# Input normalisation of a four-layer graph network moved into the first edge pass, and edge-scatter shares set anew

## What was changed

The statistics and the normalisation leave the prologue. On VectorE the statistics now stand before set 2 of the first pass, the normalisation before set 3; ScalarE has its parts at sets 1 and 2. TensorE waits for `h_aug` before the first family's sums. x is loaded after the edge lists. A path that is not taken here gets the same work in a block of its own. `UNTIL` is set anew: the six stages get 186, 29, 58, 30, 58 and 37 tiles in place of 188, 40, 65, 35, 65 and 48, and the MLP pass 402 in place of 359.

```diff
                 def _(sp):
-                    by_rows(sp, x[:], D["x"].rearrange("(p c) f -> p c f", c=C), x_in)
                     by_rows(sp, t_src.bitcast(I32), D["dst_t"], tdst_in)
                     by_rows(sp, t_i, D["src_t"], tsrc_in)
                     by_rows(sp, t_low, D["weight_t"], tw_in)
+                    by_rows(sp, x[:], D["x"].rearrange("(p c) f -> p c f", c=C), x_in)
...
                 def _(act):
-                    root(act, var_ready, std_ready, 0)
+                    act.wait_ge(x_in, 32)
                     act.wait_ge(aug_ready, 1)
-                    normalize_relu_act(act, scale_ready, h_ready)
...
                     link = linker(dve, steps)
-                    dve.wait_ge(x_in, 32)
-                    statistics(dve, link, lambda c: x[:, c, :], var_ready, std_ready, 0)
-                    dve.wait_ge(aug_ready, 1)
-                    normalize_relu(link, NORM_SCALE, False, scale_ready, h_ready)
                     dve.wait_ge(tdst_in, 32)
...
+                        input_link = linker(dve, input_steps)
                         for s in range(SETS + 3 * FAMILY):
+                            if s == 2:
+                                statistics(dve, input_link, lambda c: x[:, c, :], var_ready, std_ready, 0)
+                            if s == 3:
+                                normalize_relu(input_link, NORM_SCALE, False, scale_ready, h_ready)
...
+                            if family == 0 and part == 0:
+                                pe.wait_ge(h_ready, 2)
...
                             family, k = divmod(s, FAMILY)
+                            if s == 1:
+                                root(act, var_ready, std_ready, 0)
+                            if s == 2:
+                                normalize_relu_act(act, scale_ready, h_ready)
...
-        UNTIL = (188, 228, 293, 328, 393, 441)
+        UNTIL = (186, 215, 273, 303, 361, 398)
```

More of the change, by code:

```diff
@@ L595, in split_weights @@
             nc.vector.tensor_copy(low_pair[:], twice(t_low))
-        with signals("s_x", "s_loads", "s_zero", "s_const", "s_steps", "s_var", "s_std", "s_h", "s_w0",
-                     "s_bad", "s_spread", "s_scale", "s_tdst", "s_tsrc", "s_tw",
+        with signals("s_x", "s_loads", "s_zero", "s_const", "s_steps", "s_w0",
+                     "s_bad", "s_spread", "s_tdst", "s_tsrc", "s_tw",
                      "s_tdstf", "s_first", "s_most", "s_mostt", "s_all", "s_alls", "s_aug", "s_abs", "s_bound",
                      "s_power", "s_turned") as S:
-            (x_in, loaded, zeroed, consts, steps, var_ready, std_ready, h_ready, w0_zero,
-             bad_ready, spread_ready, scale_ready, tdst_in, tsrc_in, tw_in,
+            (x_in, loaded, zeroed, consts, steps, w0_zero,
+             bad_ready, spread_ready, tdst_in, tsrc_in, tw_in,
              tdstf_ready, first_taken, most_ready, most_turned, all_ready, all_spread, aug_ready) = S[:-4]
@@ L984, in _, with general_input @@
                         nc.vector.tensor_copy(pair_i[:], pair_r[:])
+        def general_input():
+            with signals("s_step", "s_var", "s_std", "s_scale", "s_h") as S:
+                steps, var_ready, std_ready, scale_ready, h_ready = S
+                with nc.Block() as block:
+                    @block.scalar
+                    def _(act):
+                        root(act, var_ready, std_ready, 0)
+                        normalize_relu_act(act, scale_ready, h_ready)
+                    @block.vector
+                    def _(dve):
+                        link = linker(dve, steps)
+                        statistics(dve, link, lambda c: x[:, c, :], var_ready, std_ready, 0)
+                        normalize_relu(link, NORM_SCALE, False, scale_ready, h_ready)
         def general_setup():
@@ L1045, in weigh_and_count @@
                                               "s_prefixr", "s_prefixt", "s_over", "s_overs", "s_homestep", "s_homes",
-                                              "s_lows") as S:
+                                              "s_lows", "s_istep", "s_ivar", "s_istd", "s_iscale", "s_ih") as S:
                 hots_ready, fed, taken, summed, added, spare_ready, plain_ready = *S[0:5], *S[7:9]
@@ L1049, in weigh_and_count @@
                 (sums_taken, rank_steps, prefixed, prefix_ready, prefix_taken, over_ready, over_spread, home_steps,
-                 homes_ready, lows_ready) = S[9:19]
+                 homes_ready, lows_ready, input_steps, var_ready, std_ready, scale_ready, h_ready) = S[9:24]
                 def ring(name, n, shape, dt):
@@ L2249, in program @@
         with nc.Else():
+            general_input()
             general_setup()
```

## The program it belongs to

```python
edge_index = jnp.stack([src, dst])
h = jnp.maximum(_layernorm(x, axis=-1), 0.0)
x = x + _L0_gnn_ref(h, edge_index, edge_weight, ...)   # h@W, segment_sum(h[src]*w), layernorm
h = jnp.maximum(_layernorm(x, axis=-1), 0.0)
x = x + _L1_gnn_ref(h, edge_index, ...)                # two degree-normalised layers with tanh
h = jnp.maximum(_layernorm(x, axis=-1), 0.0)
x = x + _L2_gnn_ref(h, edge_index, edge_attr_32, ...)  # gated MLP on every edge, update MLP
h = jnp.maximum(_layernorm(x, axis=-1), 0.0)
x = x + _L3_gnn_ref(h, edge_attr_96, ...)              # segment_sum(h[src]*bases), MLP
return x
```

## Baseline

| | |
|---|---|
| median of 3 runs | 2090.72 us |
| profiled execution: time / span | 2090.39 us / 2088.7 us |
| PE busy | 1719.2 us (82%) |
| DVE busy | 1531.2 us (73%) |
| ACT busy | 807.5 us (39%) |
| POOL busy | 1054.9 us (51%) |
| scatter instruction (L1035) | x800, mean 1180 ns |

### One profiled run, no edit

One profiled execution on the slowest core, in us unless ns is written; L12 is line 12 of the kernel. 1 busy time (PEld: TensorE's weight loads), 2 busy tenths in 40 slices (PEclk: granted clock), 3 DMA queues, 4 the chain that ended last, 5 costly groups with the idle time before them and its releaser, 6 DMA issues. The chain is left out here.

```text
span 2088.7 us, 50937 instructions
## 1 busy us (share of the span) xinstructions
PE 1719.2 (82%) x18502; PEld 1559.8 (75%) x18502; DVE 1531.2 (73%) x3762; ACT 807.5 (39%) x1694; POOL 1054.9 (51%) x997
## 2 busy tenths in 40 slices
PE   0699999999619638823699999999999739999996
PEld 0488888888519538823588888888888539999995
DVE  7978889797443352352588888888888459999992
ACT  1477777777120020003466656566565220000001
POOL 2218888888577486656777777777400200000000
PEclk9999999999759858956799999999999759999996
DMA  2657787877429457712899999999864009999980
GB/s 68 254 225 262 291 294 279 307 274 281 196 62 377 160 204 281 267 38 89 283 288 280 290 297 277 292 280 289 242 195 146 0 19 377 393 375 386 383 319 26
DMA packets 154635, 503.72 MB, mean 241 GB/s; under 512 B 32531, under 2 KB 32531, under 8 KB 142986
## 3 DMA queue, kind: packets, MB, share of 16 engines
q1 hardware_dynamic: 114084, 329.77, 46.3%
q0 software_dynamic: 32368, 106.55, 14.6%
q10 hardware_dynamic: 7920, 64.00, 7.8%
HBM read 341.59 MB, written 158.62 MB: 239 GB/s over the span
## 5 line engine op out<-in xcount | busy, mean ns | idle before, releaser
L1035 POOL DMA_INDIRECT slots<-row_stage,rows_i x800 | 944.0, 1180 | 274.0 <-issue 226.2
L1989 ACT ACTIVATE m_both<-ps,unpower 128x1536 f32<-128x1536 f32 x147 | 226.6, 1542 | 52.8 <-PE ps L1920 52.7
L1933 PE MATMUL ps<-t,m_both 128*97 128x80 f32 x2350 | 235.3, 253 | 2.3 <-DVE t L2044 2.3
L1266 PE MATMUL ps<-hot_cd,hot_src 125*128 125x300 f16 (+2 forms) x800 | 221.9, 277 | 13.3 <-DVE hot_low L1133 12.6
L2135 PE MATMUL ps<-p_hot,p_msg 128*96 128x80 f32 x2350 | 228.7, 250 | 3.1 <-DVE p_msg L2172 2.9
L1933 PEld LDWEIGHTS ps<-t,m_both 128*97 128x97 f32 x2350 | 213.8, 166 | 11.8 <-DVE t L2044 2.4
L1270 PE MATMUL ps<-hot_cd,hot_low 125*128 125x300 f16 (+2 forms) x800 | 221.2, 277 | 0.0
L1268 PE MATMUL ps<-hot_cd,hot_high 125*128 125x300 f16 (+2 forms) x800 | 221.2, 277 | 0.0
L1920 PE MATMUL ps<-store,m_sel 125*128 125x192 f16 x2350 | 220.7, 247 | 0.0
L1395 PE MATMUL ps<-step_blocks,store 125*96 125x200 f16 x2000 | 178.6, 250 | 47.7 <-PEq L314 41.5
L2135 PEld LDWEIGHTS ps<-p_hot,p_msg 128*96 128x96 f32 x2350 | 212.1, 165 | 4.5 <-issue 3.4
(11 more groups left out here) (272 smaller groups left out, 2740.6 us busy)
## 6 DMA issues: line engine op xcount, KB each, us to landing
slots<-clear SPq DMA_DIRECT2D x147, 520.0 KB, 5.1
pairs<-slots SPq DMA_DIRECT2D x108, 520.0 KB, 6.5
row_stage<-in_edge_rows POOLq DMA_DIRECT2D x46, 1105.0 KB
m_rows<-slots SPq DMA_DIRECT2D x93, 520.0 KB
p_rows<-slots SPq DMA_DIRECT2D x93, 520.0 KB, 6.3
m_src<-src_rows SPq DMA_DIRECT2D x147, 256.0 KB
p_src<-src_rows SPq DMA_DIRECT2D x147, 256.0 KB
step_blocks<-blocks ACTq DMA_DIRECT2D x30, 1250.0 KB, 9.1
```

The source lines that it names most:

```text
L1035: pool.indirect_dma_start(slots, bass.IndirectOffsetOnAxis(ap=rows_i[:, j:j + 1], axis=0), row_stage[s % 2][:, k, :], None).then_inc(scatt ...
L1266: pe.matmul(window(bank), hot_src[r][:, k, :], cells, start=(k == COVER[0]), stop=(k == COVER[-1]))
L1933: mm = pe.matmul(ps[0:F1, SCATTER_BANK + s % 2, 0:WIN_PART], both[i % 3][:, k, 0, :], hot[i % 3][:, k, :], start=(c == 0), stop=(c == C - 1))
L1989: nc.scalar.activation(both[i % 3][:].rearrange("p (q g) b f -> p q (g b) f", g=2)[:, :, :, 0:F], ps[:, 0:Q, 0:4 * F].rearrange("p q (g f) ...
```

## A guess before measuring

VectorE was taken to bound the prologue and early first pass, PE the pass from 93 us and the MLP pass, GpSimd's scatter the tails; 2090.7 - 2 - 34 + 1 = 2055 us, range 2046 to 2067.

## Measured

Faster: a run takes 1.6% less time than it did.

The kernel takes 2057.89 us, median of 4 runs (2055.19 to 2059.77), against 2091.4 us before (4 runs): a ratio of 0.9838, 95% interval 0.9821 to 0.9855, or 34 us less. The profiled execution took 2055.19 us with a span of 2053.6 us, 35.1 us less than the span before. PE is busy for 1723.6 us, DVE 1529.3, ACT 808.9, POOL 1069.1, each within 15 us of before: no work has gone, waiting has.

A forecast was written before the change was run, and what follows sets the result against it.

The forecast's parts named there:

- The tails: Three tails where GpSimd's scatter ends last: 27 tiles fewer at 1.27 us each, nearly all counting, -34 us.
- the other engines end just ahead of the new ends: Three tails: other engines end just before GpSimd's new ends, VectorE at 971.0 us against 972 in the last.
- The prologue: Before the first pass: with x loaded last, VectorE's index chain starts at about 6.5 us, 15.5 us earlier.
- Paid in full: First pass, sets 2 and 3: VectorE is always busy, so the moved 13.6 us come back whole; net with prologue -2 us.
- The MLP pass: 402 scatter tiles end 578 us into a 658 us pass, before the last loads; longer overlap costs about 1 us.
- The danger named: MLP pass catches up with the scatter: at 1.7 us a tile, some 80 us wait, about 2130 us; slower 0.04.

## Looking back

### Why the prediction was right, and where its steps missed

**The main cause.** Three tails between the passes ended with GpSimd alone at work on its scatter, and the change takes 27 scatter tiles out of them. In the traces they shrank by 13.1, 4.9 and 15.5 us, 33.5 of the 35.1 us by which the span fell. With the new shares alone the kernel took 0.9858 (0.983 to 0.9886) of the time before, with the move of the normalisation alone 0.9978 (0.996 to 0.9996), and with both 0.9838. The predicted 2055 us, 2046 to 2067, held the measured 2057.89. That the sum came so close is in part luck: the prologue gave 3.8 us less than forecast, the first pass cost 6.2 us less, and 2.4 us came on top in stages that the prediction did not count.

**The tails, -34 us forecast, -33.5 in the trace.** 27 tiles at 0.97 us and 0.30 us of issue make 34.3 us, and that held in sum. Stage by stage it did less well: 11 tiles gave 13.1 us in the first tail and 15.5 in the last (14.0 forecast), and the middle gave 4.9 us for 5 tiles (6.4 forecast). With the same 35 tiles the middle took 60.8 and 57.2 us in two traces, and with the same 30 tiles 55.9 and 53.5. Some scatters there take 2.2 to 4.3 us, five of them in the first and three in the second of the traces with 35 tiles, so that stage is uncertain by some 3 us. That "the other engines end just ahead of the new ends" was wrong for two of the tails, where ScalarE, the last of them, ends 3.6 and 7.4 us ahead of GpSimd's last scatter. It had been read only in the last one, where VectorE and GpSimd now end together, at 950.36 and 950.35 us. With 14, 15 and 15 tiles less again the tails took 50.5, 45.7 and 71.0 us in place of 59.2, 55.9 and 74.0, and the kernel 2031.88 us: all three are still paced by the scatter after the change. Even the last one is, since the next stage starts 3.9 us behind GpSimd's last scatter, and started 0.6 us behind VectorE's last instruction once GpSimd had ended earlier.

**The prologue, -15.5 us forecast, -11.7 measured.** The forecast was that VectorE works out the keys 15.5 us earlier and at the old pace. This term was mis-sized. VectorE took up the sources at 6.55 us, as forecast, 16.2 us earlier than before. But it then met GpSimd's clearing of two buffers: a scaling took 2.46 us in place of 0.58, four offsets 2.98 in place of 1.07. With the clearing held back until these were done they took 0.58 and 1.08 us, and a conversion behind them 2.46 in place of 0.58. These two make 3.8 of the 4.5 us lost. The durations had been taken over from a time in which GpSimd was idle. The GPSIMD Engine Reference of the Trainium skill, section Key points, says that GpSimd shares its SBUF interfaces with VectorE and contends with instructions in a two-port mode or with two inputs in SBUF. The trace agrees that the two engines hold each other up. With the scaling it is VectorE that waits, 2.46 us in place of 0.58; beside the two-input instructions and the conversions that come a little later VectorE takes 0.99 to 1.08 us, at most 0.1 more than before, and GpSimd's five small instructions take 0.82 to 0.94 us in place of 0.3.

**"Paid in full" in the first pass, +13.6 us forecast, +7.4 measured.** The forecast was that VectorE bounds the start of this pass, so that the 13.6 us taken out of the prologue come back whole. This step failed in its size. The pass was bound by VectorE there, and the work did not hide behind TensorE: placed three sets later, when GpSimd's chain of elementwise work is over, it made the pass longer (496.3 us against 493.6), not shorter. It cost less for two reasons. The 13.6 us of the prologue held 2.3 us in which a small instruction stood behind GpSimd's clearing (2.46 us; 0.18 in the pass), and VectorE is held for 11.3 us by the same work in the pass. And the statistics, which run at 0.16 us a column whether GpSimd works or not, now fill the time of GpSimd's chain, in which the three slow one-hot builds of set 2 took 5.4 us before and 1.6 after: 3.8 us won back. 11.3 - 3.8 = 7.5. The later placement brought the 3.8 us of slow builds back, and 2.7 us of pass, so this sum is good to about 1 us. Both errors together made the move worth 4.3 us in the trace, where 2 had been forecast.

**The MLP pass, +1 us forecast, +0.3 measured.** The forecast said that 402 tiles would end some 578 us into a pass of 658, ahead of the last loads at about 600. The 658 us took in 13 us of the next stage (the pass took 644.8), but the step held: the tiles ended at 562 us, and no load waited for one. The +0.3 us can't be told from nothing, as three more traces of the pass with 402 tiles have 645.8, 645.8 and 649.0 us. The danger named was real and near: with 48 tiles more in this pass it took 681.2 us in place of 645.1, TensorE idle for 24 of 83 us before the scatter's end, and the kernel 2084.65 us.

**What stays open.** The block passes and the stages behind the MLP pass are 2.4 us longer in the trace of after, with the same work on TensorE, VectorE and ScalarE. The last of them took between 452.7 and 458.2 us in eight traces without a change of code, so this is not put down to the change. Why the slow scatters of the middle come and go, and what fills the 3.4 to 5.4 us between GpSimd's last scatter and the next stage, was not tried. With that gap, a tail in which GpSimd and VectorE end together is still paced by GpSimd.

### What to carry to other kernels

Where background work on one engine is dealt out by stage, read at each stage's barrier which engine ends last and how long behind it the next stage starts, and count only the tiles up to where the next engine would open it; a stage with slack and a consumer with a deadline set the two limits. When work is moved, take its duration from beside what it will meet: beside GpSimd the same VectorE instruction had another duration here than alone, and placing work that isn't disturbed (the statistics) beside GpSimd's chain took 3.8 us off three builds and 2.7 us off the pass.

### What the runs showed of the hardware

- A VectorE scaling of 125x800 f32 that takes 0.58 us alone took 2.46 us beside GpSimd's clearing of a buffer, ending behind it; moving the clearing by 1.1 us moved the delay to the next but one instruction, again 2.46 us. The Advanced Engine Details and Errata of the Trainium skill, section VectorE Performance Modes, say that the second VectorE port is shared, and that the two can block each other; these rows agree.
- One-hot builds in f16 took 0.88, 2.45 and 2.08 us beside GpSimd's elementwise chain and 0.43, 0.78 and 0.41 without it; the batch-norm statistics took 0.16 us a column in both cases.
- The delay goes both ways: a GpSimd elementwise step took 1.25 us at the pass's start, where the VectorE build beside it took 1.07 us in place of 0.42, and 4.19 us when it was held back until behind set 12, where the VectorE builds beside it kept their 0.41 and 0.77 us.
- Behind GpSimd's last scatter of a stage the next stage started 3.4 to 5.4 us later in six cases; behind VectorE's or ScalarE's last instruction 0.6 to 0.7 us in three.
